# Experts' first layer as half-width products in two row tiles, its bias added after the turn, and two shifts moved to VectorE

**Trace summary.** One profiled execution on the slowest core, in us unless ns is written; L12 is line 12 of the kernel. 1 busy time (PEld: TensorE's weight loads), 2 busy tenths in 40 slices (PEclk: granted clock), 3 DMA queues, 4 the chain that ended last, 5 costly groups with the idle time before them and its releaser, 6 DMA issues.

```text
span 426.4 us, 8502 instructions
## 1 busy us (share of the span) xinstructions
PE 412.2 (97%) x3106; PEld 343.3 (81%) x3106; DVE 314.0 (74%) x842; ACT 250.2 (59%) x454; POOL 165.9 (39%) x235
## 2 busy tenths in 40 slices
PE   8899999999999999999999999999899999999996
PEld 5577767788899898888889888899775778778796
DVE  6799973885799798878888987677876555445464
ACT  4687744798545457644225757988768543453320
POOL 5886110774311942200003870023633945545200
PEclk9999999999999999999999999999999999999999
DMA  3226300201000000000000050007629999994005
GB/s 105 62 65 209 102 2 10 102 2 31 2 1 2 0 2 0 3 0 2 0 2 3 0 221 2 1 2 280 275 102 374 423 423 422 419 422 194 2 2 148
DMA packets 9880, 47.07 MB, mean 110 GB/s; under 512 B 1584, under 2 KB 4272, under 8 KB 5616
## 3 DMA queue, kind: packets, MB, share of 16 engines
q1 hardware_dynamic: 7584, 43.21, 26.0%
q0 software_dynamic: 864, 2.36, 1.9%
q10 hardware_dynamic: 1392, 0.96, 0.7%
HBM read 44.96 MB, written 1.57 MB: 109 GB/s over the span
## 4 chain that ended last, share of the span: by engine, by line
PE 85%; DVE 5%; ACT 3%; POOL 3%; issue 2%; DMA 0%; ACTq 0%; POOLq 0%; DVEq 0%
PE ps L1113 8%; PE ps L1217 5%; PE ps L1043 5%; PE ps L1284 5%; PE ps L1246 4%; PE ps L1263 3%; PE ps L1022 3%; PE ps L1047 3%; PE ps L1278 3%; PE ps L1287 2%; PE ps L811 2%; PE ps L712 2%; PE ps L1093 2%; PE ps L1094 2%; PE ps L1096 2%
## 5 line engine op out<-in xcount | busy, mean ns | idle before, releaser
L2162 DVE TENSOR_TENSOR res<-ps,res 128x192 f32<-128x192 f32 x112 | 35.5, 353 | 32.5 <-PE ps L1287 26.6
L581 POOL TENSOR_SCALAR ve<-mv 128x1 f32<-128x1 f32 x32 | 10.7, 336 | 83.3 <-DVE mv L1989 53.4
L1517 ACT CAST et<-ps 128x512 fp32r<-128x512 f32 x32 | 17.2, 591 | 35.0 <-PE ps L1022 35.0
L1509 ACT ACTIVATE zz<-zz,nmx 128x1024 f32<-128x1024 f32 x16 | 18.4, 1152 | 19.5 <-DVE nmx L1965 19.4
L1640 ACT CAST ech<-ps 128x1024 fp32r<-128x1024 f32 x12 | 12.2, 1013 | 29.5 <-PE ps L1263 29.5
L1284 PE MATMUL ps<-yh,ech 128*128 128x384 f32 x96 | 28.2, 374 | 0.0
L2004 DVE CUSTOM_DVE_ANT_0 ec<-ps,zero 128x1024 f32<-128x1024 f32 x16 | 19.5, 1221 | 9.2 <-PE ps L1097 9.2
L1043 PE MATMUL ps<-V,et 128*128 128x384 f32 x128 | 25.3, 339 | 0.4 <-ACT et L1517 0.4
L1972 DVE TENSOR_TENSOR etl<-ps,et 128x512 fp32r<-128x512 f32 x32 | 20.6, 684 | 6.2 <-ACT et L1517 6.1
L641 POOL TENSOR_TENSOR xve<-xve,mhalf 128x2 f32<-128x2 f32 x8 | 7.4, 921 | 43.5 <-DVE xve L2079 43.5
L1217 PE MATMUL ps<-w1r,xsT 128*32 128x384 f32 x256 | 24.0, 492 | 0.0
(11 more groups left out here) (329 smaller groups left out, 1314.8 us busy)
## 6 DMA issues: line engine op xcount, KB each, us to landing
w1r<-in_p_w SPq DMA_DIRECT2D x16, 1152.0 KB, 10.2
w2r<-in_p_w SPq DMA_DIRECT2D x16, 1152.0 KB, 8.7
phT<-in_p_phi SPq DMA_DIRECT2D x1, 1024.0 KB, 4.7
wT<-in_p_qkv SPq DMA_DIRECT2D x1, 774.0 KB, 4.5
out<-res SPq DMA_DIRECT2D x3, 192.0 KB, 2.9
out<-res ACTq DMA_DIRECT2D x3, 192.0 KB, 3.5
wpn<-in_p_wpn SPq DMA_DIRECT2D x1, 516.0 KB, 4.1
wpT<-in_p_wp SPq DMA_DIRECT2D x1, 512.0 KB, 3.8
```

Of the source, the lines that this page charges most:

```text
L1509: sc.activation(zz[:, i % 2, :], zz[:, i % 2, :], ACT.Exp, bias=nmx[:, i:i + 1], accum_out=rsum[:, i:i + 1]).then_inc(m["e_ready"], 1)
L2162: v.tensor_tensor(res[:, i, :], bank(5 + q % 3)[:, part * D:(part + 1) * D], res[:, i, :], ALU.add).then_inc(m["yp_taken" if part or tp == ...
```

**Timings so far.**

- median of 3 runs: 426.64 us (426.57 to 428.3)
- profiled execution, its own time: 428.21 us
- its span: 426.4 us
- TensorE matmul busy: 412.2 us, 97%
- VectorE busy: 314.0 us, 74%
- ScalarE busy: 250.2 us, 59%
- GpSimd busy: 165.9 us, 39%
- chain that ended last: TensorE 85%, VectorE 5%, ScalarE 3%, GpSimd 3%
- granted clock, mean: 0.999

**Computes.**

```python
# x (2, 1024, 192), phi_n (64, 16, 192), w1 (64, 192, 384), w2 (64, 384, 192)
logits = jnp.einsum('bmd,npd->bmnp', x, phi_n)
D = jax.nn.softmax(logits, axis=1)
C = jax.nn.softmax(logits.reshape(bsz, m, n * p), axis=-1)
Xs = jnp.einsum('bmd,bmnp->bnpd', x, D)
hdn = _layernorm(Xs, ln_g[:, None, :], ln_b[:, None, :])
hdn = jnp.einsum('bnpd,ndh->bnph', hdn, w1) + b1[:, None, :]
hdn = jax.nn.gelu(hdn, approximate=False)
Ys = jnp.einsum('bnph,nhd->bnpd', hdn, w2) + b2[:, None, :]
Y = jnp.einsum('bsd,bms->bmd', Ys.reshape(bsz, n * p, d), C)
```

**Change tried.** The first layer's weights are packed as halves of 192 columns. Each half is a 64-row product and a 128-row product; the 64-row products of the two halves lie in two row tiles and go to two PSUM banks. The second half of the hidden layer now lies in the bank that `hidden_T` also writes, so `hidden(g)` waits for `hT_ready` of the group before. ScalarE copies both halves out (`h_copy`); VectorE adds the bias as it copies the turned layer; ScalarE then takes Gelu of the turned layer in place, and `expert_out` waits for that. The bias product is gone. The last two shifts of batch 1 go from GpSimd to VectorE, and VectorE's shifts come ahead of its `xsT_tiles`.

```diff
-        ON_POOL = [(0, 2), (0, 3), (0, 6), (0, 7), (1, 6), (1, 7)]
+        ON_POOL = [(0, 2), (0, 3), (0, 6), (0, 7)]
...
+        def hid_half(side):
+            return bank(side)[:, 0:W1H]
...
# TensorE
-            def hidden_bias(g):
-                if g >= 1:
-                    pe.wait_ge(m["hid_gelu"], g)
-                else:
-                    pe.wait_ge(m["xs_norm"], PAIRS + 1)
-                pe.wait_ge(m["pick_ready"], g + 1)
-                mm(bank(0)[:, 0:HID], pick[:, g % PB, :], bhl[:, 0:HID], start=True, stop=False, skip_group_check=True)
...
             def hidden(g):
                 r = g % RING
+                if g >= 1:
+                    pe.wait_ge(m["hid_copied"], g)
+                    pe.wait_ge(m["hT_ready"], g)
+                else:
+                    pe.wait_ge(m["xs_norm"], PAIRS + 1)
                 pe.wait_ge(w1_loaded[r], loaded(g))
                 pe.wait_ge(m["xsT_ready"], PAIRS + g * PAIRS // NG + 1)
-                for half in range(2):
+                for j in range(GE):
+                    for side in range(2):
+                        rows = slice(side * DB, (side + 1) * DB)
+                        mm(hid_half(side)[32 * j:32 * j + 32, :], slots(j, side, rows),
+                           w1r[r][rows, 3 * j + 2, :], start=True, stop=False,
+                           tile_position=(side * DB, 32 * j), skip_group_check=True)
+                for side in range(2):
                     for j in range(GE):
-                        last = mm(bank(0)[32 * j:32 * j + 32, 0:HID],
-                                  xsT[:, half, place_of(g, j), :, :].rearrange("d b s -> d (b s)"),
-                                  w1r[r][:, 3 * (j // 2) + j % 2 + half, :], start=False, stop=(half == 1),
+                        last = mm(hid_half(side)[32 * j:32 * j + 32, :], slots(j, 1 - side, slice(0, P)),
+                                  w1r[r][:, 3 * j + side, :], start=False, stop=True,
                                   tile_position=(0, 32 * j), skip_group_check=True)
...
             def expert_out(g):
-                pe.wait_ge(m["hT_ready"], g + 1)
+                pe.wait_ge(m["hT_gelu"], g + 1)
...
             for s in range(NG + LAG + 1):
...
-                if s + 1 < NG:
-                    hidden_bias(s + 1)
                 if 0 < s < NG:
                     out_bias(s)
...
# ScalarE
-            def gelus(g):
+            def h_copy(g):
                 act.wait_ge(m["hid_filled"], g + 1)
                 if g >= 2:
                     act.wait_ge(m["hT_filled"], g - 1)
-                sc.activation(hs[:, g % 2, :], bank(0)[:, 0:HID], ACT.Gelu).then_inc(m["hid_gelu"], 1)
+                both = bass.AP(ps[:].tensor, ps[:].offset, ap=[list(ps[:].ap[0]), [512, 2], [1, W1H]])
+                sc.copy(hs[:, g % 2, :].rearrange("p (h c) -> p h c", h=2), both).then_inc(m["hid_copied"], 1)
+
+            def gelus(g):
+                act.wait_ge(m["hT_ready"], g + 1)
+                h = hT[:, g % 2].rearrange("p c r -> p (c r)")
+                sc.activation(h, h, ACT.Gelu).then_inc(m["hT_gelu"], 1)
...
             for s in range(NG + LAG + 1):
                 if LAG - 2 <= s < NG + LAG - 2:
                     c_turn(s - LAG + 2)
+                if s < NG:
+                    gelus(s)
                 if s + 1 < NG:
-                    gelus(s + 1)
+                    h_copy(s + 1)
                 if s < NG and s % 2 == 0:
                     y_even(s)
...
# VectorE
             for j in range(PAIRS):
+                shift(1, 4 + j)
                 xsT_tiles(0, j)
-                if j < 2:
-                    shift(1, 4 + j)
...
             def h_turn(g):
                 dve.wait_ge(m["hT_filled"], g + 1)
...
-                v.tensor_copy(hT[:, g % 2].rearrange("p c r -> p (c r)"), bank(1)[:, 0:HC * P]).then_inc(m["hT_ready"], 1)
+                v.tensor_tensor(hT[:, g % 2].rearrange("p c (e r) -> p c e r", e=GE),
+                                bank(1)[:, 0:HC * P].rearrange("p (c e r) -> p c e r", c=HC, e=GE),
+                                bc(b1T[:, g].unsqueeze(3), [P, HC, GE, NB * NP]), ALU.add).then_inc(m["hT_ready"], 1)
```

More of the change, by code:

```diff
@@ L52, in build @@
     NP = a["p_phi"].shape[2] // NE
-    NG, _, W1C, HID = a["p_w1"].shape
+    NG, _, W1C, W1H = a["p_w1"].shape
+    HID = 2 * W1H
     NB, S, _ = out.shape
@@ L95, in build @@
         halves = sb("halves", [P, NB])
-        bhl = sb("bhl", [P, HID + D], F32R)
+        b2hl = sb("b2hl", [P, D], F32R)
+        b1T = sb("b1T", [P, NG, HC, GE])
         st6 = sb("st6", [P, NT, 6])
@@ L215, in build @@
         RING = 4
-        W1N, W2C = W1C * HID, GE * HC * D
+        W1N, W2C = W1C * W1H, GE * HC * D
         XN = 1 + P + 2 * DB
@@ L235, in build @@
         self_ = sb("self_", [P, NE + NB], where=biases)
-        bdup = sb("bdup", [P, HID + D], where=biases)
+        bdup = sb("bdup", [P, D], where=biases)
         gm = sb("gm", [P, NT], where=biases)
@@ L244, in build @@
         tables.close()
-        sb("beyond", [P, W1N + W2C - NE - NB - HID - D - 2 * NT - 4 * NP - 4 * KV], where=biases)
+        sb("beyond", [P, W1N + W2C - NE - NB - D - 2 * NT - 4 * NP - 4 * KV], where=biases)
         kv = [sb(f"kv{part}", [rows, KV], F32R, biases) for part, rows in (("Ah", P), ("Al", P), ("B1", P), ("B2", DB + 2))]
@@ L284, in bank @@
             return ps[:, k:k + n, :].rearrange("p k c -> p (k c)")
-        names = """in_ids in_tok in_wp in_attn in_mix in_phi v_chain a_chain p_chain x1l_zeroed
+        names = """in_b1 in_ids in_tok in_wp in_attn in_mix in_phi v_chain a_chain p_chain x1l_zeroed
               ones_ready half_ready mask_ready cnt_filled cnt_ready front_stats front_rstd xh_ready xT_filled xh_copied xl_ready
@@ L296, in build @@
             l_copied lmax_ready c_exp top_ready ctop_ready bias_ready pick_ready d_shifted d_shifted_v d_exp dispatched pair_done xs_stats
-            xs_rstd top_turned col_max ctop_filled xs_norm xsT_filled xsT_ready hid_filled hid_gelu hT_filled hT_ready y_filled
+            xs_rstd top_turned col_max ctop_filled xs_norm xsT_filled xsT_ready hid_filled hid_copied hT_filled hT_ready hT_gelu y_filled
             y_ready cT_filled cT_copied ct_lo y_split v_added yp_filled yp_taken ri_ready c_normed_a c_normed_v stored""".split()
@@ L495, in _ @@
             sp.dma_start(self_[:], a["c_sel"]).then_inc(m["in_phi"], 16)
-            sp.dma_start(bdup[:], a["p_bias"]).then_inc(m["in_phi"], 16)
+            sp.dma_start(bdup[:], a["p_b2"]).then_inc(m["in_phi"], 16)
+            sp.dma_start(b1T[:], a["p_b1"]).then_inc(m["in_b1"], 16)
             def load_w1(g):
@@ L663, in _ @@
                 xs_factors(0, j)
-            for x in ON_POOL[4:]:
-                shift(*x)
             def choose(g):
@@ L1201, in _, with hidden, slots @@
                     xs_T(1, j - 2)
-            def hidden_bias(g):
+            def hidden(g):
+                r = g % RING
                 if g >= 1:
-                    pe.wait_ge(m["hid_gelu"], g)
+                    pe.wait_ge(m["hid_copied"], g)
+                    pe.wait_ge(m["hT_ready"], g)
                 else:
                     pe.wait_ge(m["xs_norm"], PAIRS + 1)
-                pe.wait_ge(m["pick_ready"], g + 1)
-                mm(bank(0)[:, 0:HID], pick[:, g % PB, :], bhl[:, 0:HID], start=True, stop=False, skip_group_check=True)
-            def hidden(g):
-                r = g % RING
                 pe.wait_ge(w1_loaded[r], loaded(g))
                 pe.wait_ge(m["xsT_ready"], PAIRS + g * PAIRS // NG + 1)
-                for half in range(2):
+                def slots(j, half, rows):
+                    return xsT[rows, half, place_of(g, j), :, :].rearrange("d b s -> d (b s)")
+                for j in range(GE):
[5 more added lines that the diff above has]
+                for side in range(2):
                     for j in range(GE):
-                        last = mm(bank(0)[32 * j:32 * j + 32, 0:HID],
-                                  xsT[:, half, place_of(g, j), :, :].rearrange("d b s -> d (b s)"),
-                                  w1r[r][:, 3 * (j // 2) + j % 2 + half, :], start=False, stop=(half == 1),
+                        last = mm(hid_half(side)[32 * j:32 * j + 32, :], slots(j, 1 - side, slice(0, P)),
+                                  w1r[r][:, 3 * j + side, :], start=False, stop=True,
                                   tile_position=(0, 32 * j), skip_group_check=True)
@@ L1223, in hidden_T @@
             def hidden_T(g):
-                pe.wait_ge(m["hid_gelu"], g + 1)
+                pe.wait_ge(m["hid_copied"], g + 1)
                 if g >= 1:
@@ L1233, in out_bias @@
             def out_bias(g):
+                pe.wait_ge(m["pick_ready"], g + 1)
                 if g >= 1:
@@ L1237, in out_bias @@
                     pe.wait_ge(m["xs_norm"], PAIRS + 3)
-                mm(bank(2)[:, 0:D], pick[:, g % PB, :], bhl[:, HID:HID + D], start=True, stop=False, skip_group_check=True)
```

(24 more changed lines are left out.)

**After the run.** Change in run time: +2.0%.

| | before | after |
|---|---|---|
| median | 426.72 us (426.57 to 428.3, 5 runs) | 434.84 us (434.81 to 436.42, 5 runs) |
| ratio | 1 | 1.0197, 95% interval 1.0181 to 1.0212 |
| profiled execution / its span | 428.21 / 426.4 us | 434.82 / 433.0 us |

The change makes the kernel 8.1 us slower; 431.3 us was forecast, and 434.84 lies above the range. The kernel before takes either about 426.6 or about 428.3 us at the same granted clock, and its trace is of an execution at the higher one, so that the two traces differ by 6.6 us and the times by 8.1.

The account below looks back on a forecast made before the run. TensorE was taken as the limit in the expert steps, with outputs then held by ScalarE's copies and Gelu. Terms 4.0 + 3.0 + 1.0 - 0.9 - 2.1 = +5.0 us, a little less if Gelu is shorter: 431.3 us, range 427.8 to 433.8.

Parts of the forecast that it names:

- steps 14 and 15: Last two expert steps: with only one copy of the combine weights they keep the gain, 0.9 us less.
- the shifts: TensorE's two waits for the last exponentials, 2.1 us, go, since VectorE's shifts come about 3 us earlier.
- a shorter Gelu: ScalarE's Gelu: the sum comes out a little less than +5.0 us if Gelu from SBUF is shorter than from PSUM.
- the steady steps: Steps 5 to 13, with both copies: outputs start 0.44 us later in each of nine, 4.0 us more.
- steps 0 and 1: First two expert steps: they wait for VectorE's addition and ScalarE's longer list, an estimated 1.0 us more.
- the ramp: Steps 2 to 4, no combine products to cover ScalarE: outputs 2.48 us after the first copy, not 1.46; 3.0 us more.
- what TensorE saves: Expert steps: bias product gone and three quarters of the first layer's column passes left, an estimated 0.5 us less per step.
- The strongest way to the other side: ScalarE's copies and Gelu don't hold the outputs; 8 us saved over 16 steps, about 417.5 us; faster by over 0.5%: chance 0.1.

**Why the time went to 434.84 us and not to 431.3.**

The main cause of the measured outcome is where ScalarE takes Gelu: behind both copies of the combine weights and directly ahead of the outputs that need it. With Gelu moved in front of those copies and nothing else touched, the changed kernel takes 424.33 us instead of 434.84; with only Gelu's place changed in the kernel before, that kernel loses 8.9 us (435.48 against 426.62, lowest runs).

The forecast said that ScalarE's two copies and Gelu behind them would hold the outputs. It had this mechanism and the direction, and 3.5 us too little: 2.1 us in steps 14 and 15, 1.1 us in the shifts, and 0.3 us for a shorter Gelu. The table has the starts of the outputs (`expert_out`) in the traces of the changed kernel and of the kernel before with only the shifts moved, whose difference is what the rest of the change costs (a row's cost is its difference less that of the row above):

| steps | forecast | measured | from the starts |
|---|---|---|---|
| shifts | -2.1 | -2.6 on the trace, -1.0 on the lower time | spans 426.4, 424.8, 423.8 |
| 0 and 1 | +1.0 | +1.0 | 323.76 - 322.78 |
| 2 to 4 | +3.0 | +2.8 | 339.36 - 335.57 = 3.79 |
| 5 to 13 | +4.0 | +4.2 | 401.01 - 393.02 = 7.99 |
| 14 and 15 | -0.9 | +1.2 | +0.17 and +1.03 |

- **Right: the steady steps.** Forecast, 0.44 us more in each of the nine steps with two copies; measured, 6.85 instead of 6.38 us.
- **Right, with sizes that were an estimate: steps 0 and 1.** VectorE's addition and ScalarE's longer list were to cost 1.0 us. The first layer waited 1.23 us in step 0, until just behind VectorE's addition, and the outputs 0.25 us for Gelu in step 1; in all 0.98 us came.
- **Right in size, with another wait in step 2: the ramp.** Steps 2 to 4 have no combine products to cover ScalarE: 1.0 us each was forecast, 2.8 in all came. In steps 3 and 4 the outputs wait for Gelu (0.74 and 1.17 us). In step 2 it was not ScalarE but VectorE: the first layer waited 1.44 us for the bias addition, as it now shares a PSUM bank with the turned layer, and the addition stood behind a scaling of 1.65 us in VectorE's order. The changed kernel's timeline:

```profile
325.67 1.65 DVE L2161 TENSOR_SCALAR ec<-ec,riC 128x1024 f32<-128x1024 f32 x2
...
327.25 0.54 DVE L2155 TENSOR_TENSOR hT<-ps,b1T 128x384 f32<-128x384 f32 x1
...
327.88 0.56 PE L1224 MATMUL ps<-w1r,xsT 64*32 64x192 f32 x16 [1.44 <-issue]
```

  Without that wait ScalarE would have held the step nearly as long: with only Gelu's place changed in the kernel before it takes 5.13 us, here 5.29, before 4.49.
- **Wrong: steps 14 and 15 keep the gain.** That step, "have one copy and keep the gain: 0.9 us less", took the number of copies and left out what the one copy waits for and what TensorE still has to do. They cost 1.2 us, 2.1 more than forecast. In step 14 the copy that is left writes a buffer that a combine product must have read first. It starts at 405.98 us, 4.97 us after the outputs of step 13, where ScalarE's first copy came 4.36 us after them in the steady steps. In the changed kernel's timeline the bracket names that product:

```profile
405.98 1.01 ACT L1658 COPY ctf<-ps 128x1024 f32<-128x1024 f32 x1 [4.74 <-PE ps L1299]
406.88 0.53 ACT L1648 ACTIVATE hT<-hT 128x384 f32<-128x384 f32 x1
...
407.56 1.18 PE L1258 MATMUL ps<-w2r,hT 128*32 128x192 f32 x24 [0.29 <-ACT hT L1648]
...
413.49 1.18 PE L1258 MATMUL ps<-w2r,hT 128*32 128x192 f32 x24 [0.95 <-ACT hT L1648]
```

  In step 15 there is no further group, so no first layer that could cover ScalarE's chain and none that could get shorter: the step took 4.90 us before (402.02 to 406.92) and takes 5.93.
- **Wrong in size: the shifts.** TensorE's two waits, 2.1 us in the trace, did go. But the trace was of an execution at 428.21 us, and an execution at 426.6 us had 1.6 us less to regain: against it the shifts' move alone is worth 1.0 us (425.64 against 426.62). The forecast took a wait from a trace and subtracted it from a median 1.6 us below that trace's own time. Trace against trace the sum is +6.6 us, and the 1.5 us from there to the 8.1 of the medians are this term. That the order of VectorE's and GpSimd's shifts is worth this much is shown by one added wait in the kernel before: with VectorE's shift made to go first, none of 8 runs was above 427.6 us, while without the wait none of 11 was below 428.2. That the runs at 426.6 us have this order by themselves is inferred; none of them was traced.
- **Wrong, and small: a shorter Gelu.** The forecast took 0.3 us off its sum in case Gelu on SBUF is shorter than on PSUM. It is longer: 0.53 us on average, where it took 0.49.
- **Too large, without effect here: what TensorE saves.** 0.5 us a step was forecast for the bias product and the first layer. With Gelu moved in front, where TensorE sets the pace again, the step is 6.05 us instead of 6.38, a saving of 0.33: 0.18 at the bias product and 0.15 in the first layer. The first layer went from 1.32 us (362.40 to 363.72) to 1.17 (368.07 to 369.24), where three quarters would be 0.99; its 64-row products take 0.49 us of it and the next weight loads stand idle for 0.30 us at the change of tile height, in all 16 groups. The Trainium skill's page TensorEngine Tiling (Array Packing), Key Properties, says that changing the tiling mode drains TensorE; the idle 0.30 us at each change agrees with it, but loads in the old first layer had gaps of 0.19 us too, so no run here isolates the drain.

The strongest way to the other side was that ScalarE would not hold the outputs, and 417.5 us would come. It did not happen, and even with Gelu moved in front the kernel takes 424.3 us: the gain is 0.33 us a step and not 0.5, the shifts' is 1.0 and not 2.1, and the first layer's wait for VectorE stays in the first steps.

**What to carry to other kernels.**

When an operation moves to another place in a chain, write out the consuming engine's program order around it: an engine that is 40% idle still delays by whatever stands ahead of the item in its queue. Walk the last iterations one by one, since there the work that covered a wait is missing. And if a kernel has two times at the same clock, find out which of them the trace shows before a wait in it is subtracted from the median.

**What the runs showed of the hardware.**

- Large operations of VectorE and GpSimd on SBUF held each other up. VectorE's shift of 128x1024 took 1.22 us alone and 3.42 us when GpSimd's of 2.36 us had started 0.03 us ahead of it, and it ended about 1.1 us after GpSimd's did: as if it had stood still until then. With VectorE's made to go first, it took 1.22 us. If the kernel's lower time is that order, which was inferred and not traced, a difference of 0.03 us in the start decides on 1.6 us of its time. The Trainium skill's page SBUF — State Buffer, section "SBUF: two separate sides", says that VectorE (in an operation with two SBUF inputs, among others) and GpSimd take an exclusive lock on a shared pair of ports and that whoever comes second blocks for the whole instruction; by that rule the order decides, and the two orders' numbers above agree with it. In the changed kernel VectorE's scaling of two 128x1024 tiles took 1.65 us from 325.67 us on and 3.80 us from 327.71 on, where GpSimd's product of 128x1024 ran beside it (328.40 to 330.96 us).
- TensorE's granted clock fell for a moment in single executions. In the traced one with Gelu in front (425.67 us; others of it took 424.0) it was 0.59 of full speed between 318 and 322 us: 0.50, the lower of its two levels of 1.2 and 2.4 GHz, in each microsecond from 318 to 321, and 0.85 in the one behind. TensorE had stood idle from 316 to 317 us and been busy for 2.15 us of the 4 ahead of the fall. The changed kernel idled from 316 to 317 us too, was busy for 2.17 us in that stretch and kept its clock at 1.00, so nothing here tells what makes it fall. In the kernel before, the executions at 429.8 us and above have a mean clock of 0.996 where those at 428.3 have 1.00, again about 1.7 us. The rows are of the execution with Gelu in front:

```profile
314.00:318.00 4.00, 2.15 (x43) 1.22 (x45) 3.00 (x14) 1.76 (x4) 1.86 (x4) 0.99 1.02 364
318.00:322.00 4.00, 4.00 (x46) 2.41 (x39) 1.52 (x4) 1.58 (x5) 0.00 (x0) 0.59 0.56 230
```

  The columns are the stretch, its length, busy us (and instructions) of TensorE, its weight loads, VectorE, ScalarE and GpSimd, the granted clock, the DMA share and GB/s.
